# Self-attention's keys in two PSUM banks, and a new order of copies around them

**Profile.** The page is one execution under the profiler, slowest core; times in us unless marked ns, Lnnn a source line. Parts: engine busy times, 40 slices in busy tenths (PEclk is TensorE's granted clock), DMA queues, the critical chain, the costliest instruction groups (busy, mean ns, idle before and its releaser), DMA issues.

```text
span 169.1 us, 3579 instructions
## 1 busy us (share of the span) xinstructions
PE 142.1 (84%) x1271; PEld 102.4 (61%) x1271; DVE 135.1 (80%) x491; ACT 84.1 (50%) x180; POOL 79.9 (47%) x99
## 2 busy tenths in 40 slices
PE   0399999899999999695669995889999999999900
PEld 0155656345544567464335984869999779797800
DVE  0899899877459999997676899788925998979792
ACT  3046889656556724436678457649444013232300
POOL 3408881655365547435175079533870030362950
PEclk9999999999999999999999999699999999999995
DMA  4998992000000001022266000000000000011042
GB/s 100 328 349 335 421 388 100 0 0 4 0 2 0 4 6 56 0 66 62 62 134 116 6 4 0 0 4 0 4 0 0 0 4 4 0 25 41 16 109 62
DMA packets 10355, 11.88 MB, mean 70 GB/s; under 512 B 1209, under 2 KB 8257, under 8 KB 10081
## 3 DMA queue, kind: packets, MB, share of 16 engines
q1 hardware_dynamic: 9762, 11.52, 21.6%
q10 hardware_dynamic: 576, 0.14, 0.4%
HBM read 9.56 MB, written 2.10 MB: 69 GB/s over the span
## 4 chain that ended last, share of the span: by engine, by line
PE 49%; DVE 25%; POOL 10%; issue 6%; ACT 4%; DMA 3%; SPq 1%; DVEq 0%; POOLq 0%; ACTq 0%
PE ps L756 43%; DVE stats L1208 4%; PE ps L764 3%; DVE xn L1220 3%; DMA wT<-in_xattn_w 3%; POOL rstd L355 2%; DVE mv L1212 2%; ACT xT L599 2%; DVE x L1314 2%; POOL xn L491 1%; POOL ctxv L490 1%; DVE veps L1215 1%; ACT hT L589 1%; DVE vo L1277 1%; POOL hT L382 1%
## 5 line engine op out<-in xcount | busy, mean ns | idle before, releaser
L355 POOL TENSOR_TENSOR rstd<-veps,minus_half 128x4 f32<-128x4 f32 x19 | 19.4, 1025 | 27.0 <-DVE veps L1215 26.7
L756 PE MATMUL ps<-wc,ctxT 128*128 128x128 f32 x256 | 30.3, 276 | 0.0
L756 PEld LDWEIGHTS ps<-wc,ctxT 128*128 128x128 f32 x256 | 29.3, 192 | 0.3 <-issue 0.2
L1523 DVE COPY_PREDICATED vmT<-kept,ps 128x256 f32<-128x256 int16 x56 | 20.4, 437 | 3.9 <-PE ps L756 2.8
L1208 DVE BATCH_NORM_STATS2 stats<-x 128x6 f32<-128x128 f32 x80 | 17.4, 279 | 4.8 <-DMA x<-in_x 4.3
L1220 DVE TENSOR_SCALAR xn<-x,mv,rstd 128x128 f32<-128x128 f32 x64 | 18.9, 359 | 2.6 <-POOL rstd L355 2.3
L361 POOL TENSOR_TENSOR rstd<-veps,minus_half 128x4 f32<-128x4 f32 x5 | 5.2, 1033 | 29.1 <-DVE veps L1215 29.1
L756 PE MATMUL ps<-xT,w1c 128*128 128x512 f32 x32 | 16.8, 618 | 0.0
L756 PE MATMUL ps<-ctxT,wT 128*128 128x512 f32 x16 | 10.2, 738 | 7.2 <-DMA wT<-in_xattn_w 7.2
L555 ACT ACTIVATE hT<-ps,col 128x512 f32<-128x512 f32 x16 | 10.8, 688 | 6.4 <-PE ps L756 6.2
L764 PEld LDWEIGHTS ps<-ident,xn 128*128 128x128 f32 x64 | 7.6, 145 | 9.8 <-DVE xn L1220 6.8
(11 more groups left out here) (158 smaller groups left out, 309.0 us busy)
## 6 DMA issues: line engine op xcount, KB each, us to landing
w1T<-in_w1b SPq DMA_DIRECT2D x1, 2064.0 KB, 13.2
w2s<-in_w SPq DMA_DIRECT2D x1, 2048.0 KB, 17.4
x<-in_x SPq DMA_DIRECT2D x4, 256.0 KB, 4.8
ctxT<-in_ctx_cols SPq DMA_DIRECT2D x4, 256.0 KB, 5.5
ctxv<-in_ctx SPq DMA_DIRECT2D x4, 256.0 KB, 7.5
x_rows<-x SPq DMA_DIRECT2D x4, 256.0 KB, 2.3
x<-x_rows SPq DMA_DIRECT2D x4, 256.0 KB, 4.6
out<-xn SPq DMA_DIRECT2D x14, 64.0 KB, 1.7
```

The lines of the kernel that those rows point to most:

```text
L355: nc.gpsimd.tensor_tensor(rstd[:, grp(g)], veps[:, grp(g)], minus_half[:, :], ALU.pow).then_inc(rstd_ready[s], 1)
L756: return nc.tensor.matmul(o, lhsT, rhs, start=start, stop=stop)
L1523: nc.vector.copy_predicated(acc[:, t:t + 2, :], along(kept[:, t:t + 2, e].bitcast(I16), D), ps[:, RING[i % len(RING)], half * 2 * P:(half ...
```

**Timings so far.**

| what | value |
|---|---|
| time, median of 3 runs | 171.06 us (170.95 to 171.79) |
| the profiled execution: time, span | 170.9 us, 169.1 us |
| PE busy | 142.1 us (84%) |
| DVE busy | 135.1 us (80%) |
| ACT busy | 84.1 us (50%) |
| POOL busy | 79.9 us (47%) |
| chain that ended last | PE 49%, DVE 25%, POOL 10%, issue 6%, ACT 4% |

**Task.**

```python
def _mha(x, w, b, ow, ob):
    L, N, _ = x.shape                      # 32, 64; H = 4, HD = 32
    qkv = x @ w.T + b
    q, k, v = jnp.split(qkv, 3, axis=-1)
    rh = lambda t: t.reshape(L, N, H, HD).transpose(1, 2, 0, 3)
    q, k, v = (rh(q), rh(k), rh(v))
    scores = jnp.einsum('nhld,nhmd->nhlm', q, k) / np.float32(np.sqrt(HD))
    attn = jax.nn.softmax(scores, axis=-1)
    o = jnp.einsum('nhlm,nhmd->nhld', attn, v).transpose(2, 0, 1, 3).reshape(L, N, D)
    return o @ ow.T + ob
...
x = x + jnp.tanh(g_xattn[1]) * _L1_xattn_ref(_layernorm(x, axis=-1), ctx_1024, ...)
x = x + jnp.tanh(g_ffn[1]) * _L1_ffn_ref(_layernorm(x, axis=-1), ...)
```

**Modification.** Keys of groups 0 and 2 go to bank 7, those of groups 1 and 3 to bank 4. PE issues keys before queries for groups 1 to 3, and moves both transposes ahead of the keys of group 2. ACT copies the second columns, the last probabilities and the second pair of expert products ahead of group 0's key blocks, and queries and key blocks of later groups in another order. The values of group 0, whose product goes to bank 4, are made after the first two head scores, and DVE copies them after its first sum.

```diff
+KEY_BANK = (7, 4, 7, 4)
...
-                                               ps[hs, 7, :].rearrange("p (n l) -> p n l", n=N),
+                                               ps[hs, KEY_BANK[g], :].rearrange("p (n l) -> p n l", n=N),
...
             exp_c(3)
-            take_key_blocks(0)
+            take_xT_by_n(1)
             take_probT(1, 3)
             take_wc(1)
-            take_xT_by_n(1)
+            take_key_blocks(0)
             take_key_blocks(1)
+            take_queries(1)
             take_xT_by_n(2)
-            take_queries(1)
             take_xT_by_n(3)
             take_key_blocks(2)
             take_queries(2)
+            take_key_blocks(3)
             take_queries(3)
-            take_key_blocks(3)
             take_wc(2)
...
-                act.wait_ge(vd_filled, (1, 3, 2, 4)[g])
+                act.wait_ge(vd_filled, (2, 3, 1, 4)[g])
...
-                mm(ps[:, 7, :], ipT[:, 1, :], xnl[:, :, 8 * g:8 * g + 8]).then_inc(kd_filled, 1)
+                mm(ps[:, KEY_BANK[g], :], ipT[:, 1, :], xnl[:, :, 8 * g:8 * g + 8]).then_inc(kd_filled, 1)
...
             wc_half(2, 0)
             prob_values(1, 3)
+
+            pe.wait_ge(prep_taken, J_WC + 2)
+            keys_d(1)
+            query_d(1)
             wc_half(2, 1)
+            x_transposes(SA, 2)
+            x_transposes(SA, 3)
             pe.wait_ge(kd_ready, 1)
-            keys_d(1)
-            x_transposes(SA, 2)
-            query_d(1)
-            x_transposes(SA, 3)
+            keys_d(2)
+            query_d(2)
             pe.wait_ge(kd_ready, 2)
             pe.wait_ge(kd_half_ready, 1)
-            keys_d(2)
-            query_d(2)
+            keys_d(3)
             query_d(3)
-            pe.wait_ge(kd_ready, 3)
-            pe.wait_ge(kd_half_ready, 2)
-            keys_d(3)
...
-            pe.wait_ge(prep_taken, J_WC + 2)
-            self_values(0)
             pe.wait_ge(x3_ready, G)
             self_values(2)
...
             head_scores(0)
             head_scores(1)
+            self_values(0)
             pe.wait_ge(prep_taken, J_WC + 3)
             self_values(1)
             self_values(3)
...
-                                                  ps[hs, 7, :].rearrange("p (n l) -> p n l", n=N),
+                                                  ps[hs, KEY_BANK[g], :].rearrange("p (n l) -> p n l", n=N),
...
-                dve.wait_ge(vd_filled, g + 1)
+                dve.wait_ge(vd_filled, 2)
...
-            take_values(0)
             shift_heads(0)
             shift_heads(1)
             sum_heads(0)
+            take_values(0)
             shift_heads(2)
```

**Effect.** Change in run time: -1.2%.

The changed kernel took 169.05 us (median of 4 runs, 168.61 to 170.28) against 171.00 us for the kernel before (4 runs). The ratio is 0.9884, 95% interval 0.9842 to 0.9926: faster by 1.2%. The profiled execution took 168.61 us. An execution more than 1.5% above the fastest of its kernel counts as slow and is left out of the ratios, though not of the medians: that was one of the ten of the change without the reorder, and four of the ten, the profiled one among them, of the kernel with one bank and the values not moved.

The account below looks back on a forecast made before the run. No engine is full in the stretch; a chain from engine to engine through ScalarE's queue bounds it. About 2.2 us remain after the moved values product takes back 1.0 of 3.3: 171.06 - 2.2 = 168.9 us, range 168.0 to 170.2.

Parts of the forecast that it names:

- Residual and normalisations: VectorE's 2.16 us of idle time before the last residual: residual, statistics and both normalisations move forward by about 2.1 us.
- ScalarE's copies from the last column copy on: On ScalarE from 84.9 us: one column copy, keys, queries, keys, queries back to back with two banks, ending near 90.1.
- Head scores: Behind the last key blocks, which no longer wait for bank 7 to be emptied: start some 3.3 us earlier.
- The values product that moved behind the first two head scores: Behind the first two head scores: takes back about 1.0 us, half of the 2.05 us of two such products.
- About 2.2 us were to be left: Later scores, softmax and the rest come about 2.2 us earlier; data dependence should carry it to the end.
- The way to a slower kernel: TensorE's clock falls to half speed after sparse use from 81 to 90 us: about 172.0 us; chance of slower 0.05.

**Why the prediction was right, and what made the kernel faster.**

The main cause is the order of ScalarE's queue. Before, ScalarE reached the four copies of the first key block early, waited 2.53 us for GpSimd's zeroing, copied for 2.75 us, and only then copied the last probabilities, on which TensorE, the last residual, its statistics and both last normalisations hung. With the second columns, the last probabilities and the second expert products copied ahead of that key block and nothing else changed, the residual, the first head scores and the third head maximum each came 2.26 us earlier (counted from VectorE's last copy of the cross-attention's values); the whole change has 2.56 us at that maximum. With everything else of the change but the old order there, the ratio of times was 1.004 (0.9998 to 1.0082): no gain.

That a ready copy waits behind an unready one follows from a sentence of the Trainium skill, page "PSUM — Partial Sum Buffer", section "Engine vs sequencer instructions": "ScalarE/VectorE/GpSimdE queues are strict FIFO." The trace of the kernel before agrees: the probabilities' transposes ended at 77.25 + 0.44 = 77.69 us, and their copy began at 80.38, 0.03 us after the key copies' 77.60 + 2.75.

Point by point. The prediction was 168.9 us with a range of 168.0 to 170.2; measured were 169.05.

- Residual and normalisations were to come about 2.1 us earlier: 2.26 in the trace. The prediction read VectorE's idle time ahead of the residual (2.16 us) as what could be won, and expected the product to be there when VectorE came free. It was: the residual now starts right behind VectorE's statistics, with no wait.
- ScalarE's copies from the last column copy on were to run back to back and end near 90.1 us (the five lengths given add up to 89.95). They do, and the last query copy ends at 89.95 + 0.69 = 90.64 us, which is 89.96 when the 0.68 us are taken off by which this execution reached the stretch later.
- Head scores were to start some 3.3 us earlier: 3.46. The 1.20 us beyond the 2.26 come from the second bank, the new order of keys and queries and the values product moved out of the way, together.
- The values product that moved behind the first two head scores was to take back about 1.0 us: 0.90, since the lead falls from 3.46 at the first head scores to 2.56 at the third maximum. So the second bank, the order that uses it and the move that it forces are together worth 0.30 us there. Without the new order at the head of the queue they gained nothing: the third maximum came 0.34 us later than in the kernel before, and 0.46 us of that execution were lost to a fall of the clock. With all keys in one bank, but the change's order, the head scores came 1.74 us later than with two; with one bank and the values in their old place, the change's order of keys and queries put the third maximum 0.86 us behind the kernel with only the reorder.
- About 2.2 us were to be left and to be carried to the end (3.3 - 1.0 is 2.3; the prediction wrote 2.2): 2.56 at the third maximum, 2.89 at the maximum over the router's logits and 2.88 at the end of the span. The 0.33 us between the two maxima come from the stretch behind the softmax in which TensorE's clock fell to half, and which cost less in this execution: its first 32 products with the probabilities took 1.17 us instead of 1.38 and the eight products behind them 1.94 instead of 2.08. The profiled execution was only 2.29 us faster, as it reached the stretch 0.68 us later. The medians differ by 1.95.
- So the mechanism was right, and each term came within 0.2 us of its size in the trace, but that the forecast fell within 0.15 us of the median is in part luck. The trace's gain ahead of the half-speed stretch was 0.36 us larger than forecast and the median's 0.25 us smaller; the prediction had no term for the clock behind the stretch or for the start, and what they amount to in a median was not measured.
- The way to a slower kernel was a fall of TensorE's clock in a sparsely used stretch from 81 to 90 us. The granted clock was 1.00 from 70 to 104 us in the changed kernel, so it didn't come; TensorE was busy for all of 80 to 82 and 86 to 90 us and for 1.12 and 1.41 us of the two stretches of 2 us in between. It was a real way, though: in an execution of the kernel that had the change without the reorder, the clock was 0.50 from 82 to 84 us and a product took 1.15 us instead of 0.69.

What stays open: how much of the median the second bank is worth. The intervals of the whole change (0.9842 to 0.9926) and of the reorder alone (0.9881 to 0.9957) overlap, and the half-speed stretch behind moved by more than the 0.30 us of the trace. Each execution's granted clock is known over its whole span, not by stretch. With the reorder alone it was 0.961 or 0.962 in seven of ten executions, so the profiled one (0.961) was no exception. Among executions at 0.977 to 0.980, the kernel before took 170.12 to 171.19 us (12 executions), the reorder alone 169.00 and 169.35, and the whole change 169.03 and 169.07. At equal clock the reorder alone thus comes close to the whole change, on two executions each. Whether it brings the lower clock about was not shown.

**What to carry to other kernels.**

Look at an idle engine's releaser and then at what that releaser's own queue was doing: a copy that is ready but stands behind one that waits is won by exchanging two lines, if what moves up has its input by then. Before paying for a second buffer, see whether the queue order alone gives the gain; here the order at the head of one queue gave 2.26 us, and the buffer, with the orders that use it and the product that it displaced, 0.30. A product that leaves the idle time it sat in and moves into a busy stretch can cost nearly its full length: here 0.90 of about 1.0 us.

**What the runs showed of the hardware that was not expected.**

The same idle gap did not always cost TensorE its clock. In the kernel before, TensorE idled 2.33 us ahead of the last value product and the granted clock stayed 1.00 from 76 to 84 us; in the kernel with the old ScalarE order put back into the change it idled 2.32 us in the same place, and the clock read 0.84, 0.50 and 0.80 in the three stretches from 80 to 86 us. The half-speed stretch behind the softmax was in all six traces but with different length and start: over 104 to 110 us the three readings were 1.00, 0.75 and 0.50 before, 0.90, 0.50 and 0.75 after the change, and 0.50 throughout with the reorder alone. 0.50 is the lower of the clock's two levels, 1.2 GHz instead of 2.4. With the reorder alone this took 1.04 us of the 2.26 away before the logits' maximum, about half of what the whole change was worth in time. One trace of each kernel doesn't settle such a difference. Distances measured ahead of the clock's fall repeat better: the last residual came 6.27 us after the copy of the values in all four kernels with the new order at the head of ScalarE's queue.
